# Other shares of the direct row fetches in an embedding-bag network

## What was changed

Of the last field's 8 lookups, 5, 6 and 5 instead of 4, 4 and 4 are fetched by SP and ACT in the three large tiles; POOL gathers the rest. Their row numbers now come in an array of their own, laid out on the host so that four numbers in succession stand in one partition: there are 160, 192 and 160 groups ("fours") per tile instead of 128, of which SP does 90, 100 and 90. The places are new: ACT now fetches for the next tile between the products of a tile too, where before only SP did, and SP at more places. A place of SP is (tile, block, slab), one of ACT (tile, unit or product, number), and the number behind it counts fours.

```diff
-DIRECT = [4, 4, 4, 0, 0, 0]
+DIRECT = [5, 6, 5, 0, 0, 0]
 DIRECT_TILES = [t for t, count in enumerate(DIRECT) if count]
-BY_SYNC = 80
+
+FOUR = 4
+BY_SYNC = [90, 100, 90]
+SINGLE_PARTS = P // FOUR
+SINGLE_AT = [FOUR * sum(DIRECT[:t]) for t in range(len(TILES))]
...
-def sync_places(t):
-
-    return ([((0, 0, 7), 38), ((0, 0, 11), 42)] if t == 0 else
-            [((t - 1, 1, 7), 8), ((t - 1, 2, 7), 8), ((t, 0, 7), 15), ((t, 0, 11), 22), ((t, 1, 2), 27)])
-
-
-def scalar_places(t):
-
-    return [((0, 0), 32), ((0, 1), 16)] if t == 0 else [((t, 1), 16), ((t, 2), 32)]
+
+SYNC_PLACES = {
+    0: {(0, 0, 7): 38, (0, 0, 11): 35, (0, 1, 2): 17},
+    1: {(0, 1, 2): 15, (0, 1, 7): 9, (0, 1, 10): 4, (0, 2, 0): 4, (0, 2, 7): 9, (0, 2, 10): 4, (1, 0, 0): 4, (1, 0, 7): 10,
+        (1, 0, 11): 20, (1, 1, 2): 21},
+    2: {(1, 1, 2): 13, (1, 1, 7): 9, (1, 1, 10): 4, (1, 2, 0): 4, (1, 2, 7): 9, (1, 2, 10): 4, (2, 0, 0): 4, (2, 0, 7): 10,
+        (2, 0, 11): 20, (2, 1, 2): 13},
+}
+
+SCALAR_PLACES = {
+    0: {(0, "unit", 0): 14, (0, "unit", 1): 33, (0, "unit", 2): 23},
+    1: {(0, "unit", 2): 9, (0, "product", 1): 6, (0, "product", 2): 4, (0, "product", 3): 6, (0, "product", 4): 4,
+        (0, "product", 5): 6, (1, "unit", 1): 16, (1, "unit", 2): 31, (1, "unit", 3): 10},
+    2: {(1, "product", 1): 5, (1, "product", 2): 4, (1, "product", 3): 5, (1, "product", 4): 4, (1, "product", 5): 6,
+        (2, "unit", 1): 14, (2, "unit", 2): 27, (2, "unit", 3): 5},
+}
 
 
 def lay_out_fetches(places, first, end):
 
     fetches = {}
     for t in DIRECT_TILES:
-        at = first
-        for place, count in places(t):
+        at = first(t)
+        for place, count in places[t].items():
             fetches.setdefault(place, []).append((t, at, at + count))
             at += count
-        assert at == end
+        assert at == end(t)
     return fetches
 
 
-SYNC_FETCHES = lay_out_fetches(sync_places, 0, BY_SYNC)
-SCALAR_FETCHES = lay_out_fetches(scalar_places, BY_SYNC, P)
+SYNC_FETCHES = lay_out_fetches(SYNC_PLACES, lambda t: 0, lambda t: BY_SYNC[t])
+SCALAR_FETCHES = lay_out_fetches(SCALAR_PLACES, lambda t: BY_SYNC[t], lambda t: SINGLE_PARTS * DIRECT[t])
...
+            sp.dma_start(single[:, :], single_d).then_inc(single_in, 16)
...
-            registers = [sp.alloc_register(f"sync_row{i}") for i in range(max(DIRECT))]
+            registers = [sp.alloc_register(f"sync_row{i}") for i in range(FOUR)]
 
             def fetch_rows(t, first, end):
-                chunk = CHUNKS[t * FC + FC - 1]
+
                 if first == 0 and t > 1:
 
                     sp.wait_ge(rows_added, (t - 1) * FC)
-                for p in range(first, end):
-                    at = chunk.index + chunk.in_ring
-                    sp.load(registers[:DIRECT[t]], idx_all[p:p + 1, at:at + DIRECT[t]])
-                    for i in range(DIRECT[t]):
-                        place = i * DIM
+                for four in range(first, end):
+                    part, at = four // DIRECT[t], SINGLE_AT[t] + four % DIRECT[t] * FOUR
+                    sp.load(registers, single[part:part + 1, at:at + FOUR])
+                    for i in range(FOUR):
+                        p, lookup = divmod(four * FOUR + i, DIRECT[t])
                         row = sp.snap(registers[i], min_val=0, max_val=table_d.shape[0] - 1)
-                        sp.dma_start(beside[t % 2][p:p + 1, place:place + DIM],
+                        sp.dma_start(beside[t % 2][p:p + 1, lookup * DIM:(lookup + 1) * DIM],
                                      table_d[bass.ds(row, 1), :]).then_inc(by_sync_in[t], 16)
 
-            sp.wait_ge(idx_in, 16)
+            sp.wait_ge(single_in, 16)
...
-                    dve.wait_ge(by_sync_in[t], 16 * DIRECT[t] * BY_SYNC)
-                    if BY_SYNC < P:
-                        dve.wait_ge(by_scalar_in[t], 16 * DIRECT[t] * (P - BY_SYNC))
+                    dve.wait_ge(by_sync_in[t], 16 * FOUR * BY_SYNC[t])
+                    dve.wait_ge(by_scalar_in[t], 16 * FOUR * (SINGLE_PARTS * DIRECT[t] - BY_SYNC[t]))
...
-                    for fetch in SCALAR_FETCHES.get((t, u), []):
+                    for fetch in SCALAR_FETCHES.get((t, "unit", u), []):
                         fetch_rows(*fetch)
                     copy_bags(tile, u)
                 for p in range(2 * LAYERS):
                     n, blocks = p // 2, tile.blocks_of(p)
+                    for fetch in SCALAR_FETCHES.get((t, "product", p), []):
+                        fetch_rows(*fetch)
...
+    single = np.concatenate([x[FIRST_ROW[t]:FIRST_ROW[t] + P, FIELDS - 1, 0:DIRECT[t]].reshape(SINGLE_PARTS, -1)
+                             for t in DIRECT_TILES], axis=1)
```

More of the change, by code:

```diff
@@ L323, in by_side, with recommender @@
     return ap[:, 0:block.chunks * P].rearrange("p (i j b) -> p i j b", i=block.chunks, j=tile.side)
-def recommender(nc, idx_d, table_d, consts_d, params_d, biases_d, lin_b_d, w1_d, w2_d, out_d):
+def recommender(nc, idx_d, single_d, table_d, consts_d, params_d, biases_d, lin_b_d, w1_d, w2_d, out_d):
     with ExitStack() as ctx:
@@ L334, in recommender @@
         idx_all = sb("idx_all", [P, COLUMNS], I32)
+        single = sb("single", [SINGLE_PARTS, FOUR * sum(DIRECT)], I32)
         rows = sb("rows", [P, RING * DIM])
@@ L387, in recommender @@
         idx_in = sem("idx_in")
+        single_in = sem("single_in")
         small_in = sem("small_in")
@@ L599, in add_bias @@
                 last.then_inc(residual_ready, 1)
-            registers = [act.alloc_register(f"scalar_row{i}") for i in range(max(DIRECT))]
+            registers = [act.alloc_register(f"scalar_row{i}") for i in range(FOUR)]
             def fetch_rows(t, first, end):
-                chunk = CHUNKS[t * FC + FC - 1]
-                if first == BY_SYNC and t > 1:
+                if first == BY_SYNC[t] and t > 1:
                     act.wait_ge(rows_added, (t - 1) * FC)
[L608 to L612, removed]
+                for four in range(first, end):
+                    part, at = four // DIRECT[t], SINGLE_AT[t] + four % DIRECT[t] * FOUR
+                    act.load(registers, single[part:part + 1, at:at + FOUR])
+                    for i in range(FOUR):
+                        p, lookup = divmod(four * FOUR + i, DIRECT[t])
                         row = act.snap(registers[i], min_val=0, max_val=table_d.shape[0] - 1)
-                        act.dma_start(beside[t % 2][p:p + 1, place:place + DIM],
+                        act.dma_start(beside[t % 2][p:p + 1, lookup * DIM:(lookup + 1) * DIM],
                                       table_d[bass.ds(row, 1), :]).then_inc(by_scalar_in[t], 16)
             act.wait_ge(small_in, 64)
-            act.wait_ge(idx_in, 16)
+            act.wait_ge(single_in, 16)
             for tile in ALL:
@@ L848 @@
         biases[n * QUADS:(n + 1) * QUADS, 0:HIDDENS[n] // QUADS] = given(f"b1_{n}").reshape(QUADS, -1)
-    arrays = {"idx": idx, "table": given("emb_table"), "consts_in": consts, "params_in": params, "biases_in": biases,
+    single = np.concatenate([x[FIRST_ROW[t]:FIRST_ROW[t] + P, FIELDS - 1, 0:DIRECT[t]].reshape(SINGLE_PARTS, -1)
+                             for t in DIRECT_TILES], axis=1)
+    arrays = {"idx": idx, "single_in": np.ascontiguousarray(single), "table": given("emb_table"), "consts_in": consts, "params_in": params, "biases_in": biases,
               "lin_b_in": given("lin_b").reshape(1, 1)}
@@ L859 @@
     out = nc.dram_tensor("out", (1, BATCH), F32, kind="ExternalOutput").ap()
-    recommender(nc, d["idx"], d["table"], d["consts_in"], d["params_in"], d["biases_in"], d["lin_b_in"],
+    recommender(nc, d["idx"], d["single_in"], d["table"], d["consts_in"], d["params_in"], d["biases_in"], d["lin_b_in"],
                 [d[f"w1_{n}"] for n in range(3)], [d[f"w2_{n}"] for n in range(3)], out)
```

## What the kernel has to compute

```python
# x: (512, 26, 8) row numbers; emb_table: (125000, 64) f32; all arithmetic in f32
pooled = emb_table[x].sum(axis=2)              # (512, 26, 64)
feat = pooled.reshape(x.shape[0], -1)          # (512, 1664)
for w1, b1, w2, b2 in three_blocks:            # hidden widths 1024, 1024, 512
    h = relu(feat @ w1 + b1)
    feat = relu(h @ w2 + b2 + feat)
return sigmoid(feat @ lin_w + lin_b)           # (512, 1)
```

## Where the time went without the edit

| | before |
|---|---|
| time, median of 3 (range) | 1073.22 us (1072.53 to 1074.06) |
| profiled execution: its time, its span | 1074.11 us, 1072.2 us |
| POOL busy, share of the span | 774.0 us, 72% |
| PE busy | 571.0 us, 53% |
| ACT, DVE busy | 136.9 us, 128.8 us |
| indirect gathers of POOL (line 481) | 808 + 12 |
| one-row fetches of SP, of ACT | 960, 576 |
| chain of waits, by engine | POOL 68%, issue 23%, PE 7%, DMA 1% |

### Its profile

How to read it: one execution, slowest core, us unless ns; L and a number is a source line. 1 busy time by engine, 2 the same in 40 slices (tenths; PEclk the granted TensorE clock), 3 DMA queues, 4 the chain that set the end, 5 groups by cost and what they waited for, 6 DMA issues and landing times.

```text
span 1072.2 us, 14565 instructions
## 1 busy us (share of the span) xinstructions
PE 571.0 (53%) x3845; PEld 322.5 (30%) x3845; DVE 128.8 (12%) x156; ACT 136.9 (13%) x420; POOL 774.0 (72%) x824
## 2 busy tenths in 40 slices
PE   0000304005999912102799960300599998998688
PEld 0000101002546501001345630100254654457455
DVE  0100101001012111010020220100101120111111
ACT  0000000000212300000121220000021232232312
POOL 6777777777777777777777777777777777777720
PEclk9999956556999965655899995655699999999979
DMA  9942311132262531311443613131236257779893
GB/s 360 392 120 28 105 29 27 27 105 75 76 213 74 176 106 29 106 28 31 121 142 98 222 28 106 27 107 27 72 99 203 59 201 255 249 272 344 306 348 130
DMA packets 66312, 148.13 MB, mean 138 GB/s; under 512 B 20327, under 2 KB 20470, under 8 KB 66230
## 3 DMA queue, kind: packets, MB, share of 16 engines
q1 hardware_dynamic: 36220, 103.09, 26.7%
q0 software_dynamic: 26240, 26.92, 12.4%
q10 hardware_dynamic: 3770, 17.19, 4.2%
HBM read 147.13 MB, written 0.00 MB: 137 GB/s over the span
## 4 chain that ended last, share of the span: by engine, by line
POOL 68%; issue 23%; PE 7%; DMA 1%; ACT 0%; DVE 0%; POOLq 0%; ACTq 0%
POOL rows L481 67%; PE acc L746 6%; POOL slot L481 1%; DMA rows<-table,idx_all 1%; PE turned L687 1%; PE acc L706 0%; DMA idx_all<-idx 0%; ACT by_batch L560 0%; DVE bags L507 0%; ACT hidden L568 0%; POOLq L327 0%; PE lin_ps L792 0%; PE turned L673 0%; DVE feat L515 0%; PE turned L695 0%
## 5 line engine op out<-in xcount | busy, mean ns | idle before, releaser
L481 POOL DMA_INDIRECT rows<-table,idx_all x808 | 762.5, 944 | 249.1 <-issue 244.9
L746 PE MATMUL acc<-slot,feat 128*32 128x128 f32 (+4 forms) x1404 | 251.2, 404 | 37.0 <-ACT feat L552 33.0
L746 PE MATMUL acc<-w_sb,hidden 128*128 128x416 f32 (+3 forms) x1280 | 241.0, 439 | 8.6 <-ACT hidden L573 5.2
L675 PE MATMUL turned<-consts,bags 128*128 128x128 f32 x39 | 10.5, 406 | 436.8 <-DVE bags L507 419.1
L746 PEld LDWEIGHTS acc<-slot,feat 128*32 128x32 f32 (+2 forms) x1404 | 132.2, 154 | 132.1 <-issue 81.2
L507 DVE TENSOR_REDUCE bags<-rows 128x128 f32<-128x1024 f32 (+2 forms) x75 | 90.8, 1228 | 536.4 <-DMA rows<-table,idx_all 536.4
L746 PEld LDWEIGHTS acc<-w_sb,hidden 128*32 128x32 f32 (+2 forms) x1280 | 118.9, 146 | 102.7 <-issue 79.0
L675 PEld LDWEIGHTS turned<-consts,bags 128*128 128x128 f32 x39 | 6.4, 198 | 444.7 <-DVE bags L507 329.5
L515 DVE TENSOR_TENSOR feat<-turned,feat 128x384 f32<-128x384 f32 (+4 forms) x72 | 31.8, 446 | 359.2 <-PE turned L687 326.0
L552 ACT ACTIVATE feat<-turned 128x512 f32<-128x512 f32 (+4 forms) x23 | 9.1, 398 | 453.3 <-PE turned L675 426.2
L560 ACT ACTIVATE by_batch<-acc 128x416 f32<-128x416 f32 (+4 forms) x88 | 39.5, 448 | 182.0 <-PE acc L746 180.1
(11 more groups left out here) (25 smaller groups left out, 79.6 us busy)
## 6 DMA issues: line engine op xcount, KB each, us to landing
slot<-w SPq DMA_DIRECT2D x138, 512.0 KB
slot<-table SPq DMA_DIRECT2D x960, 0.2 KB
slot<-w SPq DMA_DIRECT2D x58, 256.0 KB
w_sb<-w ACTq DMA_DIRECT2D x2, 6656.0 KB, 38.7
rows<-table,idx_all POOLq DMA_INDIRECT x808, 2.5
slot<-table ACTq DMA_DIRECT2D x576, 0.2 KB
rows<-w SPq DMA_DIRECT2D x14, 512.0 KB, 8.4
w_sb<-w ACTq DMA_DIRECT2D x1, 3328.0 KB, 60.2
```

The source lines that it names most:

```text
L481: nc.gpsimd.indirect_dma_start(place, None, table_d, bass.IndirectOffsetOnAxis(ap=idx_all[:, chunk.index + g:chunk.index + g + 1], axis=0) ...
L675: last = nc.tensor.transpose(out, bag, ident)
L746: last = nc.tensor.matmul(sum_of(tile, p, s)[j * m:(j + 1) * m, 0:blocks[s].width], source[:, k], weights[:, column:column + blocks[s].width],
```

## On the chip

New time over old: 1.0197, so slower.

The change made the kernel slower: 1095.12 us (median of 4, 1090.24 to 1096.98) against 1073.64 us (median of 4) for the kernel before, a ratio of 1.0197 with a 95% interval of 1.0182 to 1.0212, that is about 21 us more.

A forecast was written before the change was run, and what follows sets the result against it. The prediction took POOL's back-to-back gathers to set the end: 1073.2 - 5.0 (four gathers less) + 2 (likeliest ring stall) = 1070.2 us. With a smaller stall as likely as a larger, it said 1069.9 us, range 1067.4 to 1074.8.

The forecast's parts named there:

- Four gathers less: On POOL: the change takes 4 gathers of 1.25 us each from it, 5.0 us off the path.
- One fetch costs ACT 0.61 us, a group of four 2.45 us: On ACT's queue: each added one-row fetch takes 0.61 us to issue, four take 2.45 us.
- The third copy of bags in the first tile: On ACT, first tile: fetches ahead of this copy put it at 279 us, where it was at 247.6 us.
- The delays summed up from there: First tile's products: 26 us later, plus 3 us each in two products; DVE's third chunk of the next tile by 379 us.
- The step that failed: Third tile: 12 us of ACT's fetches from about 754 us, last bags near 769 us, perhaps 1 us of gain.
- 15 us of fetches in each of the second and fourth products: ACT's fetches in these two products of the first tile: perhaps 3 us of added delay apiece.
- SP's fetches seem to fit: On SP's queue: its added fetches were taken to fit, with no delay put into the sum.
- The danger named for a slower kernel: First and second tile: POOL's ring held up 4 to 5 us each, about 1077 us; chance of slower 0.13.

## Looking back

### Why the prediction was wrong

The forecast was 1069.9 us, 1067.4 to 1074.8 us, faster by about 3 us; the kernel took 1095.12 us against 1073.64 us. The main cause of the outcome is ACT's queue. ACT issues 928 one-row fetches instead of 576, at 0.61 us each, in the same queue in which it copies PE's banks and the bags, and it falls so far behind that the third tile's last bags are summed 27.6 us later (797.6 us against 770.0 us). PE is busy for 92% of the time from there to the end. With 12 of the 512 groups of four fetches left out, those that ACT issues ahead of the sixth product of the first two tiles, these bags came at 771.2 us and the kernel took 1069.63 us against 1072.71 us for the kernel before in the same rounds. With the same 12 groups moved behind the sixth product the bags came at 801.0 us and the kernel took 1099.01 us: it is the sum of ACT's work that counts, and not the place of the stall.

- Four gathers less are worth 5.0 us on POOL. Right for POOL: with those 12 groups left out, it started its last gather 5.2 us earlier than in the kernel before. The kernel kept 3.1 us of that, a ratio of 0.9963 (0.9947 to 0.998), as its end was set by ACT and PE and no longer by POOL.
- One fetch costs ACT 0.61 us, a group of four 2.45 us. Right: 46 groups took 112.6 us in the third tile.
- The third copy of bags in the first tile was forecast for 279 us. Wrong, it came at 255.5 us. The forecast started the count at 119.2 us, where the first copy had ended in the kernel before; but that copy had been held by 32 groups of ACT's own fetches, and with 14 in their place it came at 93.0 us. (The delays summed up from there, 26 and twice 3 us, are also 32 us and not the 33 us of the forecast, which changes nothing.)
- The step that failed, for the third tile: "ACT fetches 5 fours after its third copy, 12 us from about 754 us, so with landing the last bags come near 769 us". The 12 us were right (11.8 us). The 754 us were taken from the kernel before, less POOL's gain, as if ACT came to that tile on time. It came 53.1 us later (output of the second tile stored at 681.0 us, before 627.9 us), the 41 groups ahead of the third copy took 100.8 us from 682.0 us, and the third copy came at 783.7 us. The forecast costed ACT's delays only for POOL's ring in the first tile and never carried them on to the second and the third.
- "15 us of fetches in each of the second and fourth products cost perhaps 3 us more apiece". Right in kind: PE waited about 1.8 us in each of them in the first tile. But the sixth product was left out of the account. There ACT had 1.75 us, in the kernel before, between its last work and the bank that it copies next, and 14.1 us of fetches stood in it: PE waited 11.6 us, and some 2 us more went to its lower clock, in each of two tiles.
- "SP's fetches seem to fit". Wrong: PE waited 7.7 and 6.8 us for slabs in the two tiles. With SP's fetches between the products left out the kernel took 1077.84 us, so they were a second contributor, though not enough alone to make the kernel faster than before.
- The danger named for a slower kernel was POOL's wait for its ring of landing places, with 1077 us. Those waits came (25.1 us in all), none of them in the first tile's products, but they didn't set the end of the changed kernel: PE took the last bags of all without waiting for them. They do set it once ACT is out of the way: without ACT's 46 groups among the third tile's own units of bags, POOL waited 14.8 us for its ring, PE waited 2.03 us for the last bags, and the kernel took 1080.65 us.

A stall of 14 us in the sixth product looks free next to POOL's ring: the sum that POOL needs by about 417 us (128 gathers of 1.25 us, 160 us, after 257.0 us) was done at 370.7 us before, which leaves some 46 us. It was not free, since the engine that caused it had further work of its own queued behind it. In the changed kernel ACT had about 23 us of room before the third tile: it had 114.9 us of work from 681.3 us on. POOL's part of the third tile's last bags was summed at 766.2 us with the 12 groups left out, and for ACT to be done by then it had to start at 651 us, where it started at 628 us before. It came 53 us late. With the 12 groups left out it came 26 us sooner, within 4 us of that mark, and this is why leaving them out gave back 25 us at once. No run fetched all 512 groups in other places that gained; whether such places exist is not shown.

The Trainium skill says, in "PSUM — Partial Sum Buffer", section "Engine vs sequencer instructions", that the queues of ScalarE, VectorE and GpSimd are strictly first in, first out; the trace of the changed kernel agrees for ACT: the third tile's third copy, whose transposes were made at 763.2 us, began only at 783.7 us, when the 66.5 us of fetches ahead of it were issued.

The Trainium skill also says, in "DMA: Bandwidth & Descriptors", section "Issuing engines are not separate DMA queues", that issuing from several engines saves only the sequencer's time, "which is usually small relative to the DMA itself". Here it is not small: a fetch of 256 bytes took 0.61 us of issue on ACT, and the sum on DVE that needed the last of them began 1.4 us after it was issued (796.2 and 797.6 us). For over a third of the span, 36%, the chain that ended last was ACT issuing.

### What to carry to other kernels

When work is moved off a busy engine into the queue of an idle-looking one, add up that queue from one deadline to the next with the new work in it, through all stages, and start each stage at the time at which the one before it now ends, not at its old time. A busy share says little for this: ACT was busy 13% of the span both before and after, since issuing isn't counted, and yet it set the end. Put such work where the engine's next duty is far off (in the kernel before, the gap ahead of the third product's first bank copy was 14.0 us, and 9.0 us of fetches put there cost PE nothing; ahead of the sixth's it was 1.75 us), and check that the sum still fits, because moving the same fetches past the stall bought nothing.

### What the runs showed of the hardware that was not expected

The pause of 11.6 us in the sixth product cost PE more than the pause: the granted clock was 1.00 in the 4 us up to it and 0.55, nearly all at the lower level of 1.2 GHz, in the 4.7 us after it, in which 8 matmuls took 5.17 us instead of 2.96 us; it was 1.00 again from 391 to 397 us. The windows of the changed kernel (length, busy time and count of PE, PEld, DVE, ACT and POOL, granted clock, share and GB/s of DMA):

```profile
370.00:374.00 4.00, 3.06 (x8) 1.44 (x8) 0.00 (x0) 0.63 (x2) 2.95 (x4) 1.00 0.61 198
...
386.30:391.00 4.70, 4.70 (x8) 2.28 (x8) 0.56 (x1) 1.50 (x4) 3.48 (x5) 0.55 0.13 28
391.00:397.00 6.00, 5.33 (x21) 2.94 (x20) 1.11 (x2) 2.77 (x8) 4.48 (x6) 1.00 0.11 23
```

The cost of issuing a one-row fetch did not rise with the load on the DMA engines: ACT needed 0.62 us each where their busy share was 0.19 (132 in 81.71 us, from 93.7 us) and 0.59 us each in the sixth product, where it was 0.82 (24 in 14.10 us).
